# Three more zero products around two token transposes of an eight-core fp32 network kernel

### What is the reference?

```python
def _ln_t(v, eps=1e-05):
    m = jnp.mean(v, axis=-1, keepdims=True)
    s = jnp.var(v, axis=-1, keepdims=True)
    return (v - m) / jnp.sqrt(s + eps)

x = _L0_conv_ref(x, ...)                 # softplus attention, 16 x 16 image
x = _L1_conv_ref(x, ...)                 # group norm, eight heads of 16
t = _to_tokens(x)
t = t + _L2_attn_ref(_ln_t(t), ...)      # one head
t = t + _L2_ffn_ref(_ln_t(t), ...)       # 8 experts, top 2, 128 -> 256 -> 128
t = t + _L3_attn_ref(_ln_t(t), ...)      # eight heads of 128
t = t + _L3_ffn_ref(_ln_t(t), ...)       # pairs of features, 128 -> 512 -> 64
x = _from_tokens(t, x)
```

### Which lines change?

Ahead of the experts, one zero product now stands before the transposes, where there was none, and two behind them, where there was one. Ahead of the eight-head attention, two stand behind the transposes, where there was one. Banks and waits are as before.

```diff
             for h in range(4, HEADS):
                 fold_out(h)
             pe.matmul(PS[:, ROUTE_BANK, 0:NCH * E], ones[0:1, :], row[:, R_BR:R_BR + NCH * E], start=True, stop=False)
+            keep_clock(1, EO_BANK[1])
             transpose_tokens(1, xe)
-            keep_clock(1, EO_BANK[1])
+            keep_clock(2, EO_BANK[1])
...
             transpose_tokens(2, xs[:, 1, :, :])
-            keep_clock(1, PT3_BANK[1])
+            keep_clock(2, PT3_BANK[1])
             pe.wait_ge(xhi_act, 2)
             pe.wait_ge(xhi_dve, 2)
             q3(0)
```

### What does the profiler show before the change?

The page is one execution under the profiler, slowest core; times in us unless marked ns, Lnnn a source line. Parts: engine busy times, 40 slices in busy tenths (PEclk is TensorE's granted clock), DMA queues, the critical chain, the costliest instruction groups (busy, mean ns, idle before and its releaser), DMA issues.

```text
span 92.4 us, 1882 instructions; the slowest of 8 cores (90.4 to 92.4 us)
## 1 busy us (share of the span) xinstructions
PE 84.6 (92%) x669; PEld 75.4 (82%) x669; DVE 59.2 (64%) x205; ACT 47.1 (51%) x113; POOL 24.0 (26%) x48
## 2 busy tenths in 40 slices
PE   5969897999997998979999999989999999999980
PEld 5967585897765985859999998779999999999870
DVE  4635452697755758785832436947699888689830
ACT  4131255266442458064824568416987767841640
POOL 5060099989992074000000000072000000000000
PEclk9999999999999999997599999999999999999999
DMA  1999999995000000000000000000000000000001
GB/s 32 224 223 291 312 330 326 309 321 194 0 0 0 4 11 0 0 0 0 0 7 0 0 0 0 0 0 7 0 0 0 0 4 0 7 0 0 0 0 57
DMA packets 2058, 6.14 MB, mean 66 GB/s; under 512 B 241, under 2 KB 1026, under 8 KB 1794
## 3 DMA queue, kind: packets, MB, share of 16 engines
q1 hardware_dynamic: 2048, 6.03, 21.8%
q10 hardware_dynamic: 2, 0.00, 0.0%
HBM read 5.90 MB, written 0.13 MB: 65 GB/s over the span
## 4 chain that ended last, share of the span: by engine, by line
PE 77%; DVE 12%; ACT 4%; issue 3%; POOL 0%; DVEq 0%; ACTq 0%; POOLq 0%
PE PS L659 8%; PE PS L391 7%; PE PS L743 4%; PE PS L732 4%; PE PS L755 4%; PE PS L643 3%; PE PS L443 3%; PE PS L648 3%; PE PS L479 3%; PE PS L492 3%; PE PS L644 3%; PE PS L457 2%; PE PS L746 2%; PE PS L718 2%; PE PS L719 2%
## 5 line engine op out<-in xcount | busy, mean ns | idle before, releaser
L391 PE MATMUL PS<-zeros 128*128 128x128 f32 x94 | 14.3, 298 | 1.1 <-POOL zeros L333 1.1
L391 PEld LDWEIGHTS PS<-zeros 128*128 128x128 f32 x94 | 13.1, 212 | 2.1 <-POOL zeros L333 1.1
L1217 DVE SCALAR_TENSOR_TENSOR tok<-PS,comb,tok 128x128 f32<-128x128 f32 x16 | 4.9, 347 | 6.6 <-PE PS L659 6.5
L922 ACT ACTIVATE hT<-PS,in_b 128x256 f32<-128x256 f32 x16 | 6.6, 469 | 4.3 <-PE PS L659 4.3
L659 PE MATMUL PS<-w,hT 128*128 128x128 f32 x64 | 8.3, 276 | 0.0
L659 PEld LDWEIGHTS PS<-w,hT 128*128 128x128 f32 x64 | 7.7, 191 | 0.4 <-issue 0.3
L948 ACT ACTIVATE p<-PS,mn 128x256 f32<-128x256 f32 x16 | 6.7, 473 | 1.1 <-DVE mn L1238 0.6
L374 POOL TENSOR_TENSOR w_hi<-w,zeros 128x256 fp32r<-128x256 f32 x8 | 6.0, 744 | 4.8 <-DVE xs L1126 4.6
L378 POOL TENSOR_TENSOR xs_hi<-xs,zeros 128x256 fp32r<-128x256 f32 x1 | 0.7, 732 | 24.7 <-DVE xs L1126 24.7
L355 POOL TENSOR_TENSOR wfold<-wraw 128x1143 f32<-128x1143 f32 x3 | 6.3, 2085 | 0.0
L375 POOL TENSOR_TENSOR w_lo<-w,w_hi 128x256 fp32r<-128x256 f32 x8 | 5.9, 737 | 0.6
(11 more groups left out here) (245 smaller groups left out, 211.5 us busy)
## 6 DMA issues: line engine op xcount, KB each, us to landing
w<-dram_w SPq DMA_DIRECT2D x2, 1024.0 KB, 14.5
wraw<-dram_wv SPq DMA_DIRECT2D x1, 576.0 KB, 6.9
woT<-dram_wo SPq DMA_DIRECT2D x1, 576.0 KB, 7.9
wraw<-dram_wq SPq DMA_DIRECT2D x1, 576.0 KB, 9.7
wraw<-dram_wk SPq DMA_DIRECT2D x1, 576.0 KB, 10.6
wf1raw<-dram_wf SPq DMA_DIRECT2D x1, 256.0 KB, 15.0
wf<-dram_wf SPq DMA_DIRECT2D x1, 256.0 KB, 15.1
in_b<-dram_b SPq DMA_DIRECT2D x1, 251.5 KB, 3.7
```

The source lines that it names most:

```text
L391: pe.matmul(PS[:, bank, 0:P], zeros[:, 0:P], zeros[:, 0:P], start=True, stop=True)
L922: act.activation(hT[:, e % 2, hc, :], PS[:, H_BANK[e % len(H_BANK)], T * hc:T * hc + T], ACT.Gelu, bias=bcol(B_B1 + HC * e + hc)).then_inc ...
```

### How fast was the old version?

| | us |
|---|---|
| time, median of 2 runs | 94.7 (94.09 to 95.31) |
| the profiled execution's own time | 94.33 |
| its span, slowest core (core 0) | 92.4 |
| spans of the eight cores | 90.4 to 92.4 |
| TensorE busy on core 0 | 84.6 (92%) |
| VectorE busy on core 0 | 59.2 (64%) |
| TensorE's share of the chain that ended last | 77% |
| zero products (L391) in that chain | 7% |

### What happened to the run time?

New time over old: 0.9907, so faster.

The changed kernel takes 93.17 us (median of 38 runs, 92.72 to 96.68) against 94.17 us for the kernel before (median of 37 runs, 93.04 to 95.31). The ratio is 0.9907, with a 95% interval of 0.989 to 0.9923: about 0.9% faster, clear of noise and within 2%.

A forecast was written before the change was run, and what follows sets the result against it. Waits through VectorE's norm and the PSUM copies bound both transposes, leaving TensorE idle. 94.33 us less 1.3 for the clock plus 0.1 direct cost gives 93.1, raised to 93.4 for cores still falling; range 92.8 to 94.7 us.

The forecast's parts named there:

- The direct cost: Three added zero products in TensorE's idle stretches at the experts' and attention's transposes: 0 to 0.1 us each, 0.1 in sum.
- A core that falls needs 1.3 us more: Behind the experts' transposes core 0, granted 1.2 GHz, spans 92.4 us where core 5 at full clock needs 91.1.
- The products mostly prevent the fall: At the experts' transposes, 0.48 us more of products should mostly keep the clock; two chances in three for an execution.
- The attention's product fits in its gap: Ahead of the attention's first product: the added product should end by about 61.33 us, within 0.25 us of idle time.
- The sum: Whole kernel: 94.33 us less 1.3 plus 0.1 is 93.1 where no core falls; forecast 93.4, 1.4% under 94.7.
- The strongest way to end slower: At the transposes: clock still falls, added products hold up those behind by 0.2 us in two or three places; 95.1 us.

### Why was the prediction right, and where its sizes were off?

The main cause: in the kernel before, TensorE stood idle for 0.34 us ahead of the experts' transposes and for 0.25 us behind them, and then, on about a third of the cores, was granted 1.2 GHz instead of 2.4 for most of the 4 us from 42 to 46 (0.58 of full speed on average, on the slowest core of the profile). That cost this core 1.29 us, and as 31 of 32 executions had such a core, the slowest core nearly always paid. Filling either idle stretch with one product of zeros of 0.22 us ended it, with 0 falls in 32 core executions for each place; with both filled, in the changed kernel, 0 of 312 fell, against 89 of 256 before. With the product ahead of the transposes alone the kernel took 93.27 us, with the attention's product alone 94.26 us, and the kernel before 94.19 us on the same chip. The same product put behind the routing products, where TensorE had nothing to fill, left the falls as they were, 31 of 80, and the time at 94.46 us, where the kernel before took 94.35 on that chip.

The Trainium skill bears on it in "TensorE: Matmul & The Clock Gate", Part 1 (The HAM clock gate): a monitor of TensorE's activity gates its clock between 1.2 and 2.4 GHz, and the stretches over which it looks run free and do not start anew with the kernel. By that, two cores with the same timeline can fare differently, and the trace agrees: cores 0 and 5 before the change began the transposes at 40.61 and 40.62 us after the same idle time, one fell and the other did not.

Point by point:

- *The direct cost is 0 to 0.1 us in each place, 0.1 in sum.* It was zero, at the lower bound for each place. From the first normalised chunk on VectorE to the first product behind the copy it is 1.34 us before and 1.34 after for the experts, 1.34 and 1.33 for the attention. In both kernels the awaited product starts 0.15 us after the copy out of PSUM has ended, and the added ones end within that time.
- *A core that falls needs 1.3 us more.* Right: 1.29 us between the two transposes, read in the kernel before on a core that fell and one that did not.
- *The products mostly prevent the fall, two chances in three that no core falls.* Too careful. The fall did not become rarer, it was gone: 34 of 39 executions had no core with a mean clock below 0.985, and the other five each had one core at 0.946 to 0.964, a deeper drop that the kernel before has about as often. One product of 0.22 us was enough, where I had counted on 0.48 us.
- *The attention's product fits in its gap.* It does, and does nothing else: in the profiled execution of the kernel before no core had a lower clock there, and alone the product gave a ratio of 0.9989 and left the falls at 33 of 88.
- *The sum: 94.33 us less 1.3 plus 0.1 is 93.1, raised to 93.4 for the chance that a core still falls, 1.4% under 94.7 us.* The 1.3 is the term that was mis-sized: the gain is 1.0 us. I took the difference between one core that fell and one that did not, but the time is that of the slowest of eight. Over the executions the slowest core's span has a median of 92.3 us before and 91.2 after, 1.1 us apart, while the median core that fell took 92.1 us and the median one that did not 90.9, 1.2 apart. Once no core falls, another core sets the end: in the profiled execution it is one that started the transposes at 41.51 us, the latest of the eight, behind a late load. And 94.7 us was the median of two runs, where 37 give 94.17. That 93.4 came out near the measured 93.17 is in part luck: 1.3 was too much, while the 0.1 for the products and the 0.3 for cores that still fall were not needed.
- *The strongest way to end slower, 95.1 us: zero products do not count for what is missing, and hold up what is behind them.* Neither happened. They do count, since one of them ended the falls. In the change they held up nothing; only the one put behind the routing products did, by about 0.2 us on cores that fell.

### What carries over to other kernels?

A short idle stretch of TensorE can cost more than its own length: here 0.59 us of waiting, in two pieces and harmless by itself, put a third of the cores at a little over half the clock for 4 us. Look for it in the granted clock of every core, not in the busy share, and fill the wait with products that nobody reads, up to the moment when the awaited data come; one such product in either place was enough, and one in a stretch that was already full did not help. When the time is that of the slowest of eight cores, count the cores that fall: taking a filler out raised them from 35% to 61% and moved the time by 0.2%, with an interval (-0.2% to +0.6%) that holds no change.

### What did the runs show of the hardware that was not expected?

- The fall depends steeply on small idle times: 61% of core executions (49 of 80) with 0.82 us of idle time around the transposes, 35% with 0.59 us, and 0 of 32 each with only the 0.34 or only the 0.25 us left. The section "HAM oscillation" of the Trainium skill's "TensorE: Matmul & The Clock Gate" tells of a kernel that falls behind much longer waits for data, of microseconds each; here the waits are tenths of one, and the measurement decides.
- Beside the fall to 0.50, the clock was granted at 0.81 from about 55 to 58.5 us on some of cores 0 to 3. TensorE was busy without a break in it, and sixteen passes of expert output took 2.42 us, in the kernel without a zero product behind the experts' transposes, where they took 2.05 in the kernel before. By the mean clocks it came in 21 of 256 core executions of the kernel before and in 0 of 312 of the changed one. What brings it is open.
- A core can run slowly without the granted clock telling it. On all eight cores of both kernels' profiled executions TensorE's first twelve passes, from 1.10 us on, take 0.24 us each while the clock reads 1.00. With one product ahead of the experts' transposes as the only change, core 3 of the profiled execution needed 94.1 us at a mean clock of 1.000. TensorE's timeline shows its zero products at 5.77 us still at half speed, 0.24 us a pass:

```profile
4.54 1.44 PE L399 MATMUL PS<-in_a 128*128 128x160 f32 x4 [0.52 <-DMA in_a<-dram_a]
5.77 1.92 PE L391 MATMUL PS<-zeros 128*128 128x128 f32 x8
```

  On core 4 of the same execution, which did not wait for its first load, they took about half:

```profile
3.82 0.81 PE L399 MATMUL PS<-in_a 128*128 128x160 f32 x4
4.46 1.05 PE L391 MATMUL PS<-zeros 128*128 128x128 f32 x8
```

  So the length of a known product checks the clock column. Whether the late load caused it is not shown, and it can't be the only cause: core 5 of the changed kernel, where TensorE did not wait for that load, took 1.91 us for the same eight passes.
- The deeper drop, 9 in 568 core executions of the two kernels together, was in no profiled execution, and where in the span it lies stays open. The change did not remove it.
